# Last layer of a fused two-layer network: the experts' down product in fp32r high and low parts, and the memory transposes ahead of it

### What is the reference?

```
# third block (per sample): attention over the normed rows and a memory
normed = rmsnorm(layernorm(x)) * norm_w ; pool = concat(normed, ctx)
attn = softmax(mask(normed q_w^T (pool k_w^T)^T / 16)) ; h = attn @ pool
alpha = sigmoid(x @ gate_w^T + gate_b) ; x += tanh(g) * ((1-alpha)*x_in + alpha*h)

# fourth block: 8 experts of 64 hidden columns, one chosen for each row
top1 = argmax(z @ Wg.T)                       # z = layernorm(x), 2048 rows
for e in range(8):
    hid = gelu((xhat * ln_scale[e] + ln_bias[e]) @ W1[e] + b1[e])
    y  += (top1 == e) * (hid @ W2[e] + b2[e])
x += tanh(g_ffn[1]) * y
```

### What was edited?

The down weights and their bias are split once, ahead of the pipeline, into a rounded high part (ScalarE) and a low part (GpSimd). In each period ScalarE copies `hid` to its high part and VectorE subtracts to get the low part. The down product then makes three fp32r passes (high by high, high by low, low by high) instead of an fp32 one, the bias two. `hotT` becomes fp32r. TensorE turns the memory before the down product instead of after it.

```diff
-        hotT = sb("hotT", [E1, T])
+        hotT = sb("hotT", [E1, T], F32R)
+        down_parts = [sb("down1_" + part, [P, G, C], F32R) for part in ("high", "low")]
+        down_b_parts = [sb("down1_b_" + part, [E1, C], F32R) for part in ("high", "low")]
+        hid_parts = [sb("hid_" + part, [P, G, T], F32R) for part in ("high", "low")]
@@ GpSimd, between periods 0 and 1
                 low_part(up_parts, up_w[:, :, :, :].rearrange("p c e h -> p c (e h)")).then_inc(low_made, 1)
+                pool.wait_ge(high_made, 3)
+                low_part(down_parts, w["down"][:, :, :])
+                nc.gpsimd.tensor_tensor(down_b_parts[1][:, :], w["down_b"][:, :], down_b_parts[0][:, :].bitcast(F32), ALU.subtract) \
+                    .then_inc(low_made, 1)
@@ ScalarE, ahead of the pipeline
+            nc.scalar.copy(down_parts[0][:, :, :], w["down"][:, :, :])
+            nc.scalar.copy(down_b_parts[0][:, :], w["down_b"][:, :]).then_inc(high_made, 1)
@@ ScalarE
+            def hidden_high(s):
+                act.wait_ge(m_done, done(s))
+                nc.scalar.copy(hid_parts[0][:, :, :], hid[:, :, :]).then_inc(hid_high, 1)
                 work(m, q_turned)
+                work(x, hidden_high)
                 work(m, mem_turned)
@@ VectorE
+            def hidden_low(s):
+                dve.wait_ge(hid_high, done(s))
+                nc.vector.tensor_tensor(hid_parts[1][:, :, :], hid[:, :, :], hid_parts[0][:, :, :].bitcast(F32), ALU.subtract) \
+                    .then_inc(hid_low, 1)
                 work(x, chosen)
                 work(f, in_stats)
+                work(x, hidden_low)
                 work(h, mix)
@@ TensorE
             def down(s):
-                pe.wait_ge(m_done, done(s))
+                pe.wait_ge(low_made, 2)
+                pe.wait_ge(hid_low, done(s))
                 for ch in range(CH):
                     to = ps_moe[:, 2, ch * C:(ch + 1) * C]
                     for j in range(G):
-                        nc.tensor.matmul(to, hid[:, j, ch * P:(ch + 1) * P], w["down"][:, j, :], start=j == 0, stop=False)
-                    last = nc.tensor.matmul(to, hotT[:, ch * P:(ch + 1) * P], w["down_b"][:, :], start=False, stop=True)
+                        in_parts(to, lambda n: hid_parts[n][:, j, ch * P:(ch + 1) * P], lambda n: down_parts[n][:, j, :], j == 0, False)
+                    for n in range(2):
+                        last = nc.tensor.matmul(to, hotT[:, ch * P:(ch + 1) * P], down_b_parts[n][:, :], start=False, stop=n == 1)
                 last.then_inc(d_ps, 1)
                 work(m, gate)
+                work(m, turn_mem)
                 work(x, down)
-                work(m, turn_mem)
```

More of the change, by code:

```diff
@@ L1546, in memory_layer @@
             signal(n) for n in "l_ps l_step p_done pT_ps pT_act pT_dve h_ps mix_step".split()]
-        (z_step, z_rstd, z_done, zT_ps, zT_done, zT_low, c_ps, hot_step, oT_ps, oT_done, up_ps, hid_done, k_ps, m_done, d_ps, o_done, stored) = [
+        (z_step, z_rstd, z_done, zT_ps, zT_done, zT_low, c_ps, hot_step, oT_ps, oT_done, up_ps, hid_done, k_ps, m_done, hid_high, hid_low, d_ps, o_done, stored) = [
             signal(n) for n in (
-                "z_step z_rstd z_done zT_ps zT_done zT_low c_ps hot_step oT_ps oT_done up_ps hid_done k_ps m_done d_ps o_done stored").split()]
+                "z_step z_rstd z_done zT_ps zT_done zT_low c_ps hot_step oT_ps oT_done up_ps hid_done k_ps m_done hid_high hid_low d_ps o_done stored").split()]
         def own_rows(tile, s):
```

### What did one profiled run look like?

One profiled execution on the slowest core, in us unless ns is written; L12 is line 12 of the kernel. 1 busy time (PEld: TensorE's weight loads), 2 busy tenths in 40 slices (PEclk: granted clock), 3 DMA queues, 4 the chain that ended last, 5 costly groups with the idle time before them and its releaser, 6 DMA issues. The chain is left out here.

```text
span 987.1 us, 15665 instructions
## 1 busy us (share of the span) xinstructions
PE 746.7 (76%) x5304; PEld 596.5 (60%) x5305; DVE 583.4 (59%) x1257; ACT 264.7 (27%) x458; POOL 295.4 (30%) x304
## 2 busy tenths in 40 slices
PE   0445697879787887788840799999938479999996
PEld 0334565667565666566630588888827357777765
DVE  1485868786877869573633464445504367677761
ACT  1013060333333150415200112222201244444331
POOL 2154132241516151312012530000770554433310
PEclk9766786977778687868575899999969699999996
DMA  5920000000000000000008930000860101111000
GB/s 137 368 88 11 1 2 11 12 11 0 21 0 21 0 11 0 11 1 12 1 17 278 350 108 28 30 21 21 260 202 17 33 26 40 32 32 33 30 14 22
DMA packets 43060, 57.07 MB, mean 58 GB/s; under 512 B 8944, under 2 KB 37520, under 8 KB 42000
## 3 DMA queue, kind: packets, MB, share of 16 engines
q0 software_dynamic: 10304, 29.36, 9.0%
q1 hardware_dynamic: 28144, 25.11, 8.1%
q10 hardware_dynamic: 4576, 2.13, 0.9%
HBM read 41.13 MB, written 15.47 MB: 57 GB/s over the span
## 5 line engine op out<-in xcount | busy, mean ns | idle before, releaser
L1422 PE MATMUL eps<-high_w,ehT_high 128*128 x152 | 63.0, 414 | 29.0 <-POOL low_w L1278 15.5
L1371 DVE TENSOR_TENSOR act_rows<-act_rows,eps 128x512 f32<-128x512 f32 x38 | 25.9, 687 | 98.5 <-PE eps L1424 69.6
L727 DVE TENSOR_REDUCE peak<-ps_att 128x4 f32<-128x1024 f32 (+1 forms) x48 | 57.8, 1220 | 31.6 <-PE ps_att L953 31.5
L868 PE MATMUL ps_att<-identr,qs 128*128 128x128 f32 x256 | 38.4, 321 | 42.0 <-POOL ks L420 30.3
L538 ACT ACTIVATE probs<-ps_att 128x1024 f32<-128x1024 f32 x48 | 48.1, 1024 | 57.2 <-PE ps_att L976 55.7
L868 PEld LDWEIGHTS ps_att<-identr,qs 128*128 128x128 f32 x256 | 34.0, 181 | 48.4 <-issue 20.9
L1423 PE MATMUL eps<-low_w,ehT_high 128*128 x152 | 61.7, 406 | 0.0
L1424 PE MATMUL eps<-high_w,ehT_low 128*128 x152 | 61.5, 405 | 0.0
L1422 PEld LDWEIGHTS eps<-high_w,ehT_high 128*128 128x128 f32 x152 | 29.6, 195 | 38.4 <-issue 31.6
L925 PE MATMUL ps_qkv<-qkv_high,conv_high 128*128 128x512 f32 (+1 forms) x64 | 31.9, 498 | 26.3 <-DVE conv_low L706 24.4
L1278 POOL TENSOR_TENSOR low_w<-raw,high_w 128x1024 fp32r<-128x1024 f32 x18 | 42.9, 2392 | 15.1 <-DMA high_w<-in_L_ffn_expert_wv 15.0
(11 more groups left out here) (300 smaller groups left out, 2169.5 us busy)
## 6 DMA issues: line engine op xcount, KB each, us to landing
slots<-zeros SPq DMA_DIRECT2D x1, 8576.0 KB, 32.0
high_w<-in_L_ffn_expert_wv POOLq DMA_DIRECT2D x8, 1024.0 KB, 7.9
raw<-in_L_ffn_expert_wv POOLq DMA_DIRECT2D x16, 512.0 KB, 5.0
high_w<-in_L_ffn_expert_proj POOLq DMA_DIRECT2D x4, 1024.0 KB, 12.9
raw<-in_L_ffn_expert_proj POOLq DMA_DIRECT2D x8, 512.0 KB, 6.0
rows<-slots SPq DMA_DIRECT2D x19, 128.0 KB, 2.1
slots<-out_rows SPq DMA_DIRECT2D x19, 128.0 KB, 1.7
ctx_in<-in_ctx SPq DMA_DIRECT2D x8, 256.0 KB, 2.7
```

The lines of the kernel that those rows point to most:

```text
L727: nc.vector.tensor_reduce(to, ps_att[half][:, :, :].rearrange("p b (i k) -> p b i k", k=w), AX.X, ALU.max).then_inc(s_max[half], 1)
L868: last = nc.tensor.transpose(ps_att[half][:, i // 2, at:at + P].bitcast(F32R), slots[half][:, ch, 2 * i:2 * i + 2, :].rearrange("p h e -> ...
L1422: nc.tensor.matmul(to, hT_high[lane][:, cc, :], high_w[:, these], start=cc == 0, stop=False)
```

### What were the times without the change?

| | |
|---|---|
| median of 3 runs | 987.52 us (987.06 to 988.15) |
| the profiled execution | 988.86 us, span 987.1 us |
| last layer in the span | from about 767 us to the end |
| time from one period of the full pipeline to the next (hid times choice at 867.43 and 889.51) | 22.08 us |
| busy in 870 to 892 us: TensorE, VectorE, ScalarE, GpSimd | 21.23, 16.20, 9.61, 9.31 us |
| granted clock, 826 to 958 us | 1.00 |
| granted clock, 964 to 970, 970 to 976, 976 to 982 us | 0.59, 0.78, 0.50 |
| start to start of fp32r passes of 256 columns in the up product, clock 1.00 (883.34 to 883.46) | 0.12 us |
| memory load of a sample, issue to landing, median | 2.7 us |
| ScalarE copy of 128x1024 to fp32r in the layer's start | 1.04 us |

### What was expected?

TensorE looked like the limit, a loop through VectorE nearly as long. Full periods 0.5, the drain's two periods 0.5 and 2.4, last period -0.3 and start 1 summed to about +4 us: 991.5 us, range 986 to 995.

### Did it help?

Change in run time: +1.2%.

| | before | after |
|---|---|---|
| median | 987.84 us (987.06 to 990.01) | 1000.69 us (995.74 to 1002.98) |
| ratio | | 1.012, 95% interval 1.0078 to 1.0161 |
| profiled execution, its span | 988.86, 987.1 us | 995.74, 993.9 us |
| start of the last layer (the copy of row numbers 1.1 us ahead of its first gather) | 766.70 us | 759.19 us |
| last layer in the span | 220.4 us | 234.7 us |

The account below looks back on a forecast made before the run.

Parts of the forecast that it names:

- VectorE has 0.6 us of slack: Full pipeline: z ends at 878.12 us and is turned on TensorE at 878.75, about 0.6 us slack in 22.08.
- the five full periods: Full pipeline: TensorE's gain becomes waiting for z; together they cost 0 to 3 us, likely 0.5.
- Part of the delay is taken back: VectorE: the 1.64 us addition is no longer held up by GpSimd, so the 1.22 us operation delays 0.6 to 1.2 net.
- TensorE's gain: Full periods: down product falls from 5.1 to 3.4 us, 1.7 less, and the 0.77 us memory wait goes.
- The drain: Samples running out: copy and subtraction exposed, about 2.4 us; second last period pays all, the one before 0.5.
- The last down product: Last period: 28 passes take about 5.8 us at half clock against 8.5; with 2.4 us exposed work, -0.3 us.
- The start: Ahead of the first sample's power step, which waited 2.26 us, GpSimd gets another 2.34 us split: about +1 us.

Follow-up runs that it names:

- the repeat: The kernel after, unchanged, run again for a second profile, against the kernel before: 1000.41 us, ratio 1.0145 (1.0094 to 1.0197).

### Why the prediction had the direction right and the size wrong

The main cause: the change moved work from TensorE to VectorE, and VectorE is in a loop that sets the period, while TensorE's saving is off it. The new 1.22 us subtraction, which makes the low part of `hid`, made each full period 1.15 us longer (22.08 to 23.23 us). With the subtraction taken out of the change (the last pass then read the high part again) the period was 22.08 us; with ScalarE's copy of `hid` and the subtraction put alone into the old kernel, which kept its fp32 product, it was 23.20 us. The change took the time from 987.84 to 1000.69 us, and it was forecast at 991.5 (986 to 995).

In the last layer alone the cost was 14.3 us in one profile and 11.6 us in the other. Here a period runs from one sample's product of `hid` with the choice to the next one's, and the drain is where the samples run out. The cost adds up like this, beside what the prediction had, each part rounded:

| part | forecast | measured in the two profiles |
|---|---|---|
| start, to the first product of `hid` | +1 | +1.7, +1.9 |
| five periods with all or nearly all stages filled | +0.5 | +5.3, +5.3 |
| lower clock in the first of them | none | +3.1, +1.8 |
| the last two intervals | +0.5 and +2.4 | +0.1 and +3.0; +0.3 and +1.3 |
| last sample, after its product of `hid` | -0.3 | +1.1, +1.2 |

- **"VectorE has 0.6 us of slack" was the step that failed.** The prediction set a delay of 0.6 to 1.2 us against that slack and took 0 to 3 us, likely 0.5, for the five full periods; they cost 5.3, and 7.0 to 8.4 with the lower clock that is told below. The slack was read where TensorE transposes `z`: `z` ended at 878.12 us and was turned at 878.75. But `z` has a second way to the up product. VectorE's statistics also release GpSimd's power step; behind it in GpSimd's list stand a layer norm product and the next sample's gather, and only then the low part of `z`, which the up product needs. In the kernel before that low part ended at 882.29 us and the up product began at 882.44, the same 0.15 us behind it as in the kernel after (883.06 and 883.21), where TensorE had been waiting for it. There was no slack, and what VectorE lost went into the period. The low part began 2.88 us after the end of `z` before the change and 2.88 after it. When the gather was moved out of that stretch, the period fell from 23.22 to 22.50 us with no other edit.
- **"Part of the delay is taken back" failed too, at a small price.** A 1.64 us addition on VectorE was held up by a GpSimd product (the normed keys), and the prediction took that product to be over by the time the delayed addition came. It moved along: the GpSimd power step ahead of it ran beside the new subtraction and took 2.27 us instead of 1.36, the product started later, and the addition took 1.67 us. The power step took 2.27 us as well where copy and subtraction were added alone. The net delay, 1.15 us, was still inside the 0.6 to 1.2 us that were forecast. The Trainium skill, page "GPSIMD Engine Reference", section Specifications, says that GpSimd's interfaces to SBUF are shared with VectorE, with contention for VectorE instructions that have two SBUF inputs; the subtraction is one, and this trace agrees, with 2.27 against 1.36 us.
- **TensorE's gain was real and worth nothing.** The prediction had it turn into waiting, which is what happened. The down product went from about 5.1 us to 4.2 (forecast 3.4). Even without the subtraction the period stayed at 22.08 us, and the up product waited 0.37 us for GpSimd's low part. With the subtraction in place, TensorE waited 1.47 us for the memory load and 0.71 us for `z`. Putting the memory transposes back behind the down product removed the first wait, made the second 0.89 us, and left the period at 23.23 us: the order of the two doesn't matter.
- **The drain was right in kind.** With nothing to hide ScalarE's copy, VectorE's mix of the attention starts later and so does `z`, which the last interval between two samples pays. It cost 3.0 us in one profile and 1.3 in the other, where 2.4 was forecast; the interval before it cost 0.1 and 0.3, where 0.5 was. These sizes are rough, as the clock changes in this stretch: in the old kernel, and in the old kernel with the weights' split alone, the same interval took 18.33 and 17.26 us. With the subtraction left out it cost nothing (18.33 us), so the mix waits for VectorE's subtraction, and with it for the copy, but not for the copy by itself.
- **The last down product was mis-sized.** The prediction took 5.8 us for 28 passes at half clock. From the first pass to the addition it took 7.24 us: the passes of the weights start 0.21 us apart, which alone would make 5.9 us for 28, and the rest are gaps around the bias passes. The fp32 product of before took 8.5 us, as the prediction had read, but with clocks of 0.72 (973 to 978 us) and 0.59 (978 to 983), not at half clock all the way. With 2.4 us of copy and subtraction ahead of it that made +1.1, not -0.3.
- **The start was mis-sized.** The prediction set a split of 2.34 us against a wait of 2.26 us that GpSimd had ahead of its first power step, and said about +1, which these two numbers don't give. The split took 2.79 us, and that of the bias, which was left out, 0.71. With the weights' and bias split alone in the old kernel the power step came 1.28 us later (14.75 to 16.03 us from the layer's start) and the first product of `hid` 2.07 us later. TensorE then began later, and 25 to 30 us behind the layer's start, where the clock had been 1.00, it was 0.76. That the later clock makes up the rest is argued, not shown by a run.
- **A lower clock in the first full period wasn't forecast at all.** It was 0.50 to 0.62 for some 10 us after TensorE had been busy 3.2 of 5 us, and cost 3.1 us; in a second execution of the same kernel it cost 1.8. It came without the subtraction as well (1.85 us), and not with the transposes put back, nor in the old kernel with the subtraction or the weights' split alone. The clock also fell for a while ahead of the first product of `hid`, to 0.66 from 810 to 815 us with the transposes put back, and to 0.53 and 0.79 from 815 to 825 us with the gather moved. What brings it is open, and so is whether the wait for the memory load has a part in it.

The direction came out right, but not for the main reason: of the 4 us forecast, 0.5 stood for the full periods, and 3.6 for the start, the drain and the last sample. Those parts measured 5.9 and 4.7 us, and the full periods 8.4 and 7.0.

For the change the layers of the profiles and the times agree: 14.3 and 11.6 us, against 12.9 us between the medians, and 13.1 in the repeat. Without the subtraction they don't quite: 3.6 us in the layer, 9.5 us by the medians. There the old kernel ran in six of 13 executions at a mean granted clock of 0.853 to 0.860, which none of the changed kernels that ran beside it reached (0.850 at most); against the median of the other seven the difference is 6.5 us. For the old kernel with copy and subtraction alone it is 5.8 us in the layer, 10.4 by the medians (1.0%, 0.3 to 1.7%) and 7.3 against those seven. The grouping was made after the fact, and what is left over is open.

### What carries over to other kernels?

Work taken from the busiest engine is worth something only if its list is part of the loop that sets the period, the longest one. Before work is put on another engine, follow every way from the operation that will be delayed to the next one of its kind, through each engine's list, and take the smallest slack found on any of them. A busy share of 97% (TensorE, 21.23 of 22 us) beside one of 74% (VectorE) didn't tell which of them set the period. An operation of the same list that has nothing to do with the data (here a gather for a sample that enters the pipeline) is part of the loop if it stands between two that have.

### What did the runs show of the hardware that was not expected?

A GpSimd operation on 128x6 elements took 2.27 us instead of 1.36 while VectorE ran a 128x1024 subtraction with both operands in SBUF. It ended 1.22 us behind the end of the subtraction (872.04 against 870.82 us), so most of the 1.36 us that it takes by itself came after it. And the earlier layers, which the change leaves alone, moved the whole span by more than any single part of the change: they took 766.70 us in one execution and 759.19 in another, with a granted clock of 0.66 against 0.83 between 50 and 100 us, so that spans had to be compared stage by stage.
